# Attention with its 32 heads written out, and the division by the softmax sums moved into the next stage

## The chip, the core and the metric

The kernel runs on one core of a Trainium2 chip, as one launch. The metric is the device time of an execution in microseconds. Before the change three runs took 3051.09, 3047.03 and 3053.5 us; their median is 3051.09. A core has five engines that work side by side and meet through semaphores: TensorE (PE, the matrix products; PEld is its loading of weights), VectorE (DVE), ScalarE (ACT), GpSimd (POOL) and SyncE (SP, which here issues most DMA transfers). PE, DVE, ACT and POOL work on SBUF; PE writes its results to PSUM, which DVE and ACT can read and POOL can't.

## The reference

Two blocks with residual sums. First, cross attention: x (2 x 1024 tokens of 512) is normalized, q = x w_q, k and v come from a context of 2 x 2048 tokens, in 16 heads of 32:

```python
logits = jnp.einsum('bhqd,bhkd->bhqk', q, k) * SCALE
logits = logits + bias                  # (query number - key number) * w_rel[head]
attn = jax.nn.softmax(logits, axis=-1)
out = jnp.einsum('bhqk,bhkd->bhqd', attn, v)
return out.transpose(0, 2, 1, 3).reshape(B, Tq, EMBED_DIM) @ w_proj
```

Second, a layer of experts chosen by product keys: the normalized tokens give queries, which are normalized over the batch; for each of 8 query heads the best 8 of 128 x 128 experts are found, and each token's output is a weighted sum of 64 rows of a table, with weights from a dot product with 64 other rows.

## The kernel before

Four stages follow one another, with a barrier between two of them: `project` (q, k and v for all heads; q and k go to DRAM, v stays in SBUF), `attend` (the attention of 32 heads, which are 2 batches of 16), `mix` (output projection, residual sum, normalization, queries for the experts) and `experts`.

In `attend` a head has 2048 keys in 16 steps of 128, and all 1024 queries at a time. In a step n, PE computes the scores of 128 keys against 1024 queries (`scores`, two products of 512 columns, L647), ACT takes the exponential of them (L755) into one of eight buffers `pf`, PE adds the step's product of values and exponentials to the output in PSUM (`values`, L668). POOL adds the exponentials of two steps (`add_pair`, L590, 128x1024), and PE multiplies these pair sums by ones, which gives the softmax's sums (`sums`, L676). Output and sums lie in one PSUM bank `o_ps`: the first 256 columns are the output, the next 256 the sums, both with 32 rows for each quarter of the queries.

The exponentials need the row maxima of the scores beforehand. So in each step PE also computes two products for a later head (`maximum`, L619, 128 queries by 512 keys) into one of three PSUM banks `m_ps`, and DVE takes the maximum of each (L773). A bank is used again once DVE has read it. When a head's 32 are done (step 9), DVE makes the negative maximum in two parts (L789, L793), PE transposes these (`turn_maxima`, L638, once a head, in step 10), and SP carries the rows through DRAM into two rows of the queries (`move_maxima`), so that the product of the scores subtracts them.

At step 4 of a head DVE takes the output of the head before (`take_output`, L805): it waits until the last values and sums are in, transposes the bank in blocks of 32x32 into `ot` (L810), lets PE write the bank again, takes the reciprocal of the sums (L813) and multiplies (L814) into `ao`, which holds all heads. DVE works its instructions in order; the multiplication stands ahead of the maxima of step 4 and later.

On each engine the heads are written in one order: the first four are written out, then a loop of six turns over four heads (`Fori(1, NTURN - 1)`), then the last four; ACT loops over all but the first four, SP has its own loop. Inside a loop the number that a semaphore is waited for is worked out in registers, and the first three products of a turn wait for one free bank more than they need (`Ring.room`, L529).

In `mix`, POOL gathers the 16 heads' 32 values of 128 tokens into a row of 512 (`gather_heads`, L1023, 16 times, two buffers), PE transposes it (L1038), and the product with w_proj follows (L1048).

In `project`, a small table kc (6 rows of 2048, of which four are ones and two the negative numbers of the keys) is made on 16 partitions, 128 keys each, and stored to DRAM (`store_bias`, L220); `attend` loads it for each of its four buffers of keys.

Of the kernel before, what the change touches and what calls it, by code (L numbers as in the profile page):

```python
# [13 lines left out]
F32 = mybir.dt.float32  # L14
# [77 lines left out]
def project(nc, x, ctx_t, w_q, w_kv, w_rel, ident_in, qa_d, ka_d, bq_d, kc_d, v_all, ao):  # L92
# [6 lines left out]
    with ExitStack() as ctx:  # L99
# [24 lines left out]
        nj_int = sb("nj_int", [KT, P], I32)  # L124
        kc = sb("kc", [KT, KROWS - BIAS0, P])
# [64 lines left out]
        def _(sp):  # L190
# [50 lines left out]
        def _(pool):  # L241
# [14 lines left out]
            pool.iota(nj_int[:], pattern=[[-1, P]], base=0, channel_multiplier=-P).then_inc(iota_done, 1)  # L256
# [183 lines left out]
def attend(nc, qa_d, ka_d, bq_d, kc_d, m_d, v_all, ao, ident_in):  # L440
    with ExitStack() as ctx:
        sb, psum, sem = allocators(nc, ctx, "at")
        SLOTS = 4
        UNROLL = SLOTS
# [23 lines left out]
        ot = sb("ot", [P, 2, QT, DH])  # L468
# [4 lines left out]
        rsum = sb("rsum", [P, QT])  # L473
# [21 lines left out]
        ao_made = sem("ao_made")  # L495
# [11 lines left out]
        def has_maxima(u, n, last):  # L507
            return not last or u + ahead(n) < UNROLL

        def uses(u, n, first, last):  # L510

            for k in range(2):
                if has_maxima(u, n, last):
                    yield "max", product_of(n) + k
            if n == TURN_MAX and not (last and u == UNROLL - 1):
                yield "turn", 0

        class Ring:


            def __init__(self, base, shift=0):
                self.base, self.shift, self.n = base, shift, 0

            def next(self):

                self.n += 1
                return self.base + self.n, (self.shift + self.n - 1) % MB

            def room(self):  # L529

                return self.base + self.n + (0 if self.n > MB else 1)

# [3 lines left out]
        FIRST = sum(len(list(uses(u, n, True, False))) for u in range(UNROLL) for n in range(STEPS))  # L536
        TURN = sum(len(list(uses(u, n, False, False))) for u in range(UNROLL) for n in range(STEPS))
        SHIFT = 0
        assert FIRST % MB == 0 and TURN % MB == 0
        NTURN = NHEAD // UNROLL  # L540

# [3 lines left out]
        def _(sp):  # L545
# [23 lines left out]
            with sp.Fori(0, NTURN - 1) as r:  # L569
                for u in range(SLOTS):  # L570
                    move_maxima(r * SLOTS + u + 1, (u + 1) % SLOTS)

                    sp.wait_ge(s_full, r * (SLOTS * STEPS) + (u + 1) * STEPS)
                    load(r * SLOTS + u + SLOTS, u)
            for u in range(1, SLOTS):
                move_maxima(NHEAD - SLOTS + u, u)

        @block.gpsimd
        def _(pool):
# [13 lines left out]
            def head(j, u, first=False, last=False):  # L593
                for m in range(PAIRS):
                    add_pair(j, m)
                    if m == MAKE_V and not (first and u == 0) and not (last and u == UNROLL - 1):

                        pool.wait_ge(av_done, j * STEPS + PB)
                        make_v(j + 1, u + 1)
# [3 lines left out]
            for u in range(UNROLL):  # L603
                head(u, u, first=True)
            with pool.Fori(1, NTURN - 1) as r:
                for u in range(UNROLL):
                    head(r * UNROLL + u, u)
            for u in range(UNROLL):
                head(NHEAD - UNROLL + u, u, last=True)

        @block.tensor
        def _(pe):
            def maximum(i, u, k, room, bank):
# [4 lines left out]
                pe.wait_ge(m_free, room)  # L618
# [16 lines left out]
            def turn_maxima(i, room, bank):  # L635
                pe.wait_ge(mx_made, i + 1)
                pe.wait_ge(m_free, room)
                pe.transpose(m_ps[bank][0:2 * QT, 0:P], mx[:], ident[:]).then_inc(m_full, 1)  # L638
# [21 lines left out]
            def values(j, u, n):  # L660
# [6 lines left out]
                for s in range(QB):  # L667
                    last = pe.matmul(into(0, s), vs[u % 2][:, n, :], quarter(pf[n % PB], s),  # L668
# [11 lines left out]
            def products(j, u, t):  # L680
                for back, m in VALUES.get(t, []):
                    if not back or not isinstance(j, int) or j:
                        values(j - back, (u - back) % UNROLL, 2 * m)
                        values(j - back, (u - back) % UNROLL, 2 * m + 1)
                for back, m in SUMS.get(t, []):
                    if not back or not isinstance(j, int) or j:
                        sums(j - back, m)

            def ring_use(j, u, n, kind, k, ring):
                use, bank = ring.next()  # L690
                if kind == "max":
                    maximum(j + ahead(n), (u + ahead(n)) % SLOTS, k, ring.room(), bank)
                else:
                    turn_maxima(j + 1, ring.room(), bank)

            def head(j, u, ring, first=False, last=False):
                for t in range(PAIRS):
                    n = 2 * t
                    two = [(n + s, kind, k) for s in range(2) for kind, k in uses(u, n + s, first, last)]
                    for step, kind, k in two[:2]:  # L700
                        ring_use(j, u, step, kind, k, ring)
                    scores(j, u, n)
                    for step, kind, k in two[2:3]:
                        ring_use(j, u, step, kind, k, ring)
                    scores(j, u, n + 1)
                    for step, kind, k in two[3:]:
                        ring_use(j, u, step, kind, k, ring)
                    products(j, u, t)
# [29 lines left out]
            values(NHEAD - 1, UNROLL - 1, STEPS - 2)  # L738
            values(NHEAD - 1, UNROLL - 1, STEPS - 1)
# [4 lines left out]
        def _(act):  # L744
# [12 lines left out]
            for u in range(UNROLL):  # L757
                head(u)
            with act.Fori(1, NTURN) as r:
                for u in range(UNROLL):  # L760
                    head(r * UNROLL + u)

        @block.vector
        def _(vec):
# [40 lines left out]
            def take_output(j, chain):  # L805
# [3 lines left out]
                wait_count(vec, ao_made, j)  # L809
                chain.mark(vec.transpose(ot[:].rearrange("p s t c -> p (s t c)"), o_ps[:]))  # L810
                chain.settle()
                vec.sem_inc(out_taken, 1)
                chain.link(vec.reciprocal(rsum[:], ot[:, 1, :, 0]))  # L813
                vec.tensor_tensor(ao[:, bass.ds(j, 1), :, :].rearrange("p o q d -> p (o q) d"), ot[:, 0, :, :],  # L814
                                  rsum[:].unsqueeze(2).to_broadcast([P, QT, DH]), ALU.mult).then_inc(ao_made, 1)

            def head(j, u, ring, chain, first=False, last=False):
                for n in range(STEPS):
                    if n == FINISH and not (first and u == 0):
                        take_output(j - 1, chain)  # L820
                    makes_mx = n == MAX_END and not (last and u == UNROLL - 1)
                    used = None
                    for kind, k in uses(u, n, first, last):
                        before = ring.base + ring.n
                        use, bank = ring.next()
                        if kind == "max":
                            maximum(u + ahead(n), k, use, bank)
                            if makes_mx and used is None:
                                used = use
                                row_maximum(u + 1, before, chain)  # L830
                        else:
                            copy_maxima(j + 1, use, bank)
                    if makes_mx:
                        if used is None:
                            row_maximum(u + 1, ring.base + ring.n, chain)
# [15 lines left out]
            ring = Ring(BEFORE, SHIFT)  # L851
            for u in range(UNROLL):
                head(u, u, ring, chain, first=True)
            base = chain.n
            PER_TURN = UNROLL * (2 + 2)
            with vec.Fori(1, NTURN - 1) as r:
                ring = Ring(r * TURN + (BEFORE + FIRST - TURN))
                chain = Chain(vec, dve, r * PER_TURN + (base - PER_TURN))
                for u in range(UNROLL):
                    head(r * UNROLL + u, u, ring, chain)  # L860
                assert chain.n == PER_TURN
            ring = Ring(BEFORE + FIRST + (NTURN - 2) * TURN)
            chain = Chain(vec, dve, base + (NTURN - 2) * PER_TURN)
            for u in range(UNROLL):
                head(NHEAD - UNROLL + u, u, ring, chain, last=True)
# [8 lines left out]
def mix(nc, x, w_proj, w_q, ident_in, ao, x2_d, xn_d, q_d, mvq):  # L874
# [7 lines left out]
    with ExitStack() as ctx:  # L882
# [133 lines left out]
        def _(pool):  # L1016
            def gather_heads(c):
                for s in range(TPC):
# [4 lines left out]
                    pool.tensor_copy(at[s % 2][:].rearrange("p (h d) -> p h d", h=H),  # L1023
                                     src.rearrange("p h o d -> p h (o d)")).then_inc(at_made, 1)
# [570 lines left out]
def program(nc, x, ctx_t, w_q, w_kv, w_proj, w_rel, f_wq, gamma_t, beta_t, keys_t, table, ident, out):  # L1595
    with ExitStack() as ctx:
# [13 lines left out]
        with ExitStack() as values:  # L1610
            v_all = values.enter_context(nc.sbuf_tensor("v_all", [P, NHEAD, KT, DH], F32))
# [33 lines left out]
```

## Time and profile before

The profiled execution took 3048.42 us; its span from the first to the last instruction is 3046.3 us. The mean granted clock of PE is 0.913 of full speed.

| engine | busy us | share of the span |
|---|---|---|
| PE | 2527.5 | 83% |
| DVE | 1952.7 | 64% |
| POOL | 1664.5 | 55% |
| ACT | 1079.3 | 35% |

The stages follow from the lines at work: `project` until 243 us, the loads and first maxima of `attend` until about 307, the heads until 1307.3, `mix` until 1583.7, `experts` until the end. Busy shares are means over stages with different limits, so the stretch of a stage is what is to be read, not the page's mean. The chain that ended last, which the page follows back from the end, lies in `experts` alone (its rows go back to 1583.72 us), as the stages before end in barriers.

### The profile page before, as it was taken

To read this page: it belongs to the slowest core of one execution; us is meant where nothing else is said; L and a number is where in the kernel's file an instruction comes from. 1 tells how busy PE (TensorE), PEld (TensorE's weight loads), DVE (VectorE), ACT (ScalarE), POOL (GpSimd) and SP (SyncE) were. 2 spreads that over 40 slices of the span, in tenths; PEclk is the share of its full clock that TensorE was granted. 3 is DMA by queue.
4 is the path that set the end of the run, shared out by engine and by line. 5 is a ranking of instruction groups with operands and counts; after the bars stand their busy time and mean duration, and the time that the engine had idled before them with its cause. 6 is when DMAs were issued, how large, how long until landed. Compare 5 with 4: busy or idle time off the path is not lost. (4 is left out here: it accounts for less than half of the span.)

```text
span 3046.3 us, 43715 instructions
## 1 busy us (share of the span) xinstructions
PE 2527.5 (83%) x12832; PEld 1422.1 (47%) x12832; DVE 1952.7 (64%) x5660; ACT 1079.3 (35%) x2153; POOL 1664.5 (55%) x1343
## 2 busy tenths in 40 slices
PE   8997999889898899979985787777777777777777
PEld 6884555555555555547762333333333333333332
DVE  4335777777676677533337767677677767766774
ACT  3221544445444445532222233233323323323322
POOL 1111666556565656710007776666676776667674
PEclk9996999999999999989997898888898888889889
DMA  6633111211211211032319999999999999999996
GB/s 208 184 124 94 38 44 34 49 33 35 48 33 34 49 33 33 2 136 108 117 70 364 409 410 406 407 381 397 378 409 383 395 400 387 396 381 395 397 408 272
DMA packets 204757, 676.38 MB, mean 222 GB/s; under 512 B 24424, under 2 KB 26056, under 8 KB 199304
## 3 DMA queue, kind: packets, MB, share of 16 engines
q0 software_dynamic: 147456, 536.94, 44.7%
q1 hardware_dynamic: 57120, 137.13, 14.8%
q8 instruction: 101, 1.65, 0.2%
q14 instruction: 80, 0.66, 0.1%
HBM read 623.07 MB, written 50.91 MB: 221 GB/s over the span
## 5 line engine op out<-in xcount | busy, mean ns | idle before, releaser
L1361 PE MATMUL ex_acc<-ex_ring,ex_diag 128*128 128x512 f32 x2048 | 1027.8, 662 | 354.2 <-ACT ex_diag L1413 354.2
L1336 POOL DMA_INDIRECT ex_ring<-table,ex_idx x1024 | 988.3, 965 | 443.9 <-issue 319.1
L1536 DVE CUSTOM_DVE_ANT_0 ex_ring<-ex_ring,ex_xn 128x512 f32<-128x512 f32 x1024 | 641.2, 688 | 378.7 <-DMA ex_ring<-table,ex_idx 324.7
L1361 PEld LDWEIGHTS ex_acc<-ex_ring,ex_diag 128*128 128x128 f32 x2048 | 427.3, 214 | 934.0 <-issue 552.2
L590 POOL TENSOR_TENSOR at_pc<-at_pf 128x1024 f32<-128x1024 f32 x256 | 609.8, 2382 | 424.5 <-ACT at_pf L755 424.4
L773 DVE TENSOR_REDUCE at_mpart<-at_m_ps 128x1 f32<-128x512 f32 x978 | 614.4, 683 | 265.8 <-PE at_m_ps L619 264.7
L755 ACT ACTIVATE at_pf<-at_s_ps 128x1024 f32<-128x1024 f32 x512 | 497.0, 1021 | 556.0 <-PE at_s_ps L647 553.4
L619 PE MATMUL at_m_ps<-at_ka,at_qa 100*128 100x512 f32 x978 | 386.9, 441 | 85.5 <-DVE at_mpart L773 65.0
L1413 ACT ACTIVATE ex_diag<-ex_ident,ex_coef 128x128 f32<-128x128 f32 x1024 | 313.1, 388 | 319.1 <-DVE ex_coef L1555 311.6
L647 PE MATMUL at_s_ps<-at_qa,at_ka 102*128 102x512 f32 x1024 | 326.1, 405 | 0.3 <-ACT at_pf L755 0.3
L668 PE MATMUL at_o_ps<-at_pf,at_vs 128*32 128x256 f32 x4096 | 280.4, 399 | 0.0
L619 PEld LDWEIGHTS at_m_ps<-at_ka,at_qa 100*128 100x128 f32 x978 | 169.2, 193 | 232.0 <-DVE at_mpart L773 148.7
L1408 ACT ACTIVATE ex_th<-ex_arg 128x8 f32<-128x8 f32 x128 | 26.7, 209 | 674.9 <-DVE ex_arg L1544 674.9
L647 PEld LDWEIGHTS at_s_ps<-at_qa,at_ka 102*128 102x128 f32 x1024 | 195.6, 194 | 53.1 <-issue 3.3
L668 PEld LDWEIGHTS at_o_ps<-at_pf,at_vs 128*32 128x32 f32 x4096 | 113.5, 112 | 134.0 <-issue 83.3
L676 PE MATMUL at_o_ps<-at_pc,at_ones 128*32 128x256 f32 x2048 | 152.5, 381 | 0.9 <-POOL at_pc L590 0.9
L244 POOL TENSOR_TENSOR pj_ct_lo<-ao,pj_ct_hi 128x2048 fp32r<-128x2048 f32 x7 | 32.3, 4609 | 152.9 <-ACT pj_ct_hi L320 152.9
L1075 PE MATMUL mx_qp<-mx_xh,mx_wq_hi 128*128 128x512 f32 (+1 forms) x256 | 108.0, 422 | 1.4 <-DVE mx_xl L1165 1.4
L1023 POOL COPY mx_at<-ao 128x512 f32 (+1 forms) x16 | 10.7, 670 | 172.3 <-PE mx_tp L1038 169.7
L1184 DVE BATCH_NORM_STATS2 mx_stq<-mx_qs 128x512 f32 (+1 forms) x48 | 33.2, 692 | 109.1 <-ACT mx_qs L1128 109.1
L405 DVE SCALAR_TENSOR_TENSOR pj_lo<-pj_acc,pj_hi 128x512 fp32r<-128x512 f32 x48 | 33.0, 690 | 108.9 <-ACT pj_hi L330 108.6
L1075 PE MATMUL mx_qp<-mx_xh,mx_wq_lo 128*128 128x512 f32 (+1 forms) x256 | 101.0, 395 | 0.0
(134 smaller groups left out, 2257.5 us busy)
## 6 DMA issues: line engine op xcount, KB each, us to landing
at_ka<-ka_d SPq DMA_DIRECT2D x96, 256.0 KB
ex_ring<-table,ex_idx POOLq DMA_INDIRECT x1024, 7.3
at_qa<-qa_d SPq DMA_DIRECT2D x96, 128.0 KB
q_d<-mx_qs SPq DMA_DIRECT2D x12, 1024.0 KB, 4.0
ex_qt<-q_d SPq DMA_DIRECT2D x12, 1024.0 KB, 8.6
ao<-ctx_t SPq DMA_DIRECT2D x8, 1024.0 KB, 7.9
ka_d<-pj_hi SPq DMA_DIRECT2D x32, 256.0 KB, 2.9
ka_d<-pj_lo SPq DMA_DIRECT2D x32, 256.0 KB, 3.6
```

The source lines that it names most:

```text
L590: pool.tensor_tensor(pc[m % PC][:], pf[2 * m % PB][:], pf[(2 * m + 1) % PB][:], ALU.add).then_inc(pair_made, 1)
L619: pe.matmul(m_ps[bank][:], qa[u][0:MAX0, qt * P:(qt + 1) * P].bitcast(F32R), ka[u][0:MAX0, kc * CH:(kc + 1) * CH].bitcast(F32R), start=Tru ...
L647: last = pe.matmul(s_ps[n % 2][:, k * CH:(k + 1) * CH], ka[u][0:KROWS, n * P:(n + 1) * P].bitcast(F32R), qa[u][0:KROWS, k * CH:(k + 1) * C ...
L668: last = pe.matmul(into(0, s), vs[u % 2][:, n, :], quarter(pf[n % PB], s), start=(n == 0), stop=False)
L676: last = pe.matmul(into(1, s), ones[:], quarter(pc[m % PC], s), start=False, stop=(m == PAIRS - 1))
L755: act.activation(pf[n % PB][:], s_ps[n % 2][:], ACT.Exp).then_inc(exp_done, 1)
L773: vec.tensor_reduce(mpart[u % 2][:, k // KC, k % KC:k % KC + 1], m_ps[bank][:], AX.X, ALU.max)\
L1075: last = pe.matmul(qp[k % 4][:], w_part[:, d, k * P:(k + 1) * P].bitcast(F32R), x_part[:, bass.ds(c & 1, 1), d, :].rearrange("p o t -> p ( ...
L1336: pool.indirect_dma_start(ring[g % RG][:, k, :], None, table, bass.IndirectOffsetOnAxis(ap=idx[u][:, n:n + 1], axis=0),).then_inc(rows_in[ ...
L1361: last = pe.matmul(acc[u][:], diag[g % 2][k][:], ring[g % RG][:, k, D:EW], start=(g == 0 and k == 0), stop=(g == PH - 1 and k == TOPK - 1))
L1413: act.activation(diag[g % 2][k][:], ident[:], ACT.Copy, scale=coef[g % 2][:, k:k + 1]).then_inc(diag_made, 1)
L1536: chain.mark(vec.tensor_tensor_reduce(down, down, xn[u][:], 1.0, 0.0, ALU.mult, ALU.add, hid[g % 2][:, k:k + 1]))
```

## The change

`attend` gets no loop: on every engine the 32 heads are written out, with constant numbers for the waits, and each product of maxima waits for just the bank that it needs. `take_output` transposes output and sums by two instructions, the output straight into `ao`, the sums into a buffer `rt`; the reciprocals go into `rinv`, a buffer for all heads that lives until the end of `mix`; the multiplication is gone. `gather_heads` multiplies where it copied. And the table kc is made on 128 partitions, 16 keys each.

```diff
-        nj_int = sb("nj_int", [KT, P], I32)
-        kc = sb("kc", [KT, KROWS - BIAS0, P])
+        nj_int = sb("nj_int", [P, KT], I32)
+        kc = sb("kc", [P, KROWS - BIAS0, KT])
...
-                sp.dma_start(kc_d.rearrange("r (b t) -> b r t", t=P), kc[:]).then_inc(bias_out, 16)
+                sp.dma_start(kc_d.rearrange("r (b t) -> b r t", t=KT), kc[:]).then_inc(bias_out, 16)
...
-            for u in range(UNROLL):
-                head(u, u, first=True)
-            with pool.Fori(1, NTURN - 1) as r:
-                for u in range(UNROLL):
-                    head(r * UNROLL + u, u)
-            for u in range(UNROLL):
-                head(NHEAD - UNROLL + u, u, last=True)
+            for j in range(NHEAD):
+                head(j)
...
-            ring = Ring(BEFORE, SHIFT)
-            for u in range(UNROLL):
-                head(u, u, ring, first=True)
-            assert ring.n == FIRST
-            with pe.Fori(1, NTURN - 1) as r:
-                ring = Ring(r * TURN + (BEFORE + FIRST - TURN))
-                for u in range(UNROLL):
-                    head(r * UNROLL + u, u, ring)
-                assert ring.n == TURN
-            ring = Ring(BEFORE + FIRST + (NTURN - 2) * TURN)
-            for u in range(UNROLL):
-                head(NHEAD - UNROLL + u, u, ring, last=True)
...
+            ring = Ring(BEFORE)
+            for j in range(NHEAD):
+                head(j, ring)
...
                 vec.wait_ge(sum_done, j * PAIRS + PAIRS + PC)
                 vec.wait_ge(av_done, j * STEPS + STEPS + PB)
-                wait_count(vec, ao_made, j)
-                chain.mark(vec.transpose(ot[:].rearrange("p s t c -> p (s t c)"), o_ps[:]))
+                chain.mark(vec.transpose(ao[:, j, :, :].rearrange("p q d -> p (q d)"), o_ps[:, 0:QW]))
+                chain.mark(vec.transpose(rt[j % 2][:].rearrange("p q d -> p (q d)"), o_ps[:, QW:2 * QW]))
                 chain.settle()
                 vec.sem_inc(out_taken, 1)
-                chain.link(vec.reciprocal(rsum[:], ot[:, 1, :, 0]))
-                vec.tensor_tensor(ao[:, bass.ds(j, 1), :, :].rearrange("p o q d -> p (o q) d"), ot[:, 0, :, :],
-                                  rsum[:].unsqueeze(2).to_broadcast([P, QT, DH]), ALU.mult).then_inc(ao_made, 1)
-
-            def head(j, u, ring, chain, first=False, last=False):
+                chain.mark(vec.reciprocal(rinv[:, j, :], rt[j % 2][:, :, 0]))
+
+            def head(j, ring, chain):
...
                     src = ao[:, bass.ds((c // 2) * H, H), bass.ds((c & 1) * TPC + s, 1), :]
-                    pool.tensor_copy(at[s % 2][:].rearrange("p (h d) -> p h d", h=H),
-                                     src.rearrange("p h o d -> p h (o d)")).then_inc(at_made, 1)
+                    share = rinv[:, bass.ds((c // 2) * H, H), bass.ds((c & 1) * TPC + s, 1)]
+                    pool.tensor_tensor(at[s % 2][:].rearrange("p (h d) -> p h d", h=H),
+                                       src.rearrange("p h o d -> p h (o d)"),
+                                       share.to_broadcast([P, H, DH]), ALU.mult).then_inc(at_made, 1)
```

The loops of DVE, ACT and SP go in the same way.

## Rows read from the trace of the kernel before

**Rows 1.** L638; stretches: length, busy PE, PEld, DVE, ACT, POOL, clock, DMA share, GB/s
```profile
L638 PE MATMUL at_m_ps<-at_ident,at_mx x32: 272/273/380, 279.1 to 1273.3; 128*16 128x128 f32 x32
...
307.64:1273.30 965.66, 881.77 (x7706) 516.83 (x7705) 694.97 (x1168) 465.63 (x480) 591.72 (x270) 0.97 0.16 37
370.26:400.83 30.57, 28.55 (x258) 16.88 (x257) 23.10 (x40) 15.51 (x16) 19.70 (x10) 1.00 0.18 41
...
525.67:561.49 35.82, 30.09 (x259) 17.67 (x258) 23.34 (x40) 15.62 (x16) 19.71 (x10) 0.95 0.15 36
...
1211.92:1244.15 32.23, 30.12 (x258) 17.41 (x257) 23.17 (x40) 15.51 (x16) 19.74 (x10) 0.95 0.01 2
```

**Rows 2.** Waits of PE, 300 to 1280 us (us in total, times, longest)
```profile
PE at_m_ps L619 <- DVE at_mpart L773: 65.0, 30, 2.2
PE at_m_ps L619 <- issue: 18.8, 5, 4.0
```

**Rows 3.** Order of time, 386 to 391.5 us (start, us, instruction, idle before it)
```profile
386.86 0.71 DVE L810 STREAM_TRANSPOSE at_ot<-at_o_ps 128x512 f32<-128x512 f32 x1
387.14 0.62 PE L647 MATMUL at_s_ps<-at_qa,at_ka 102*128 102x512 f32 x2
387.18 2.37 POOL L590 TENSOR_TENSOR at_pc<-at_pf 128x1024 f32<-128x1024 f32 x1 [1.56 <-ACT at_pf L755]
387.60 0.40 PE L619 MATMUL at_m_ps<-at_ka,at_qa 100*128 100x512 f32 x1
387.71 0.21 DVE L813 RECIPROCAL at_rsum<-at_ot 128x8 f32<-128x8 f32 x1
...
387.83 0.63 PE L647 MATMUL at_s_ps<-at_qa,at_ka 102*128 102x512 f32 x2
387.95 1.87 DVE L814 TENSOR_TENSOR ao<-at_ot,at_rsum 128x256 f32<-128x256 f32 x1
...
389.75 1.87 DVE L773 TENSOR_REDUCE at_mpart<-at_m_ps 128x1 f32<-128x512 f32 x3
...
390.48 0.50 PE L619 MATMUL at_m_ps<-at_ka,at_qa 100*128 100x512 f32 x1 [2.02 <-DVE at_mpart L773]
```

**Rows 4.** Instructions on tile at_ot (ns min/median/max, first and last start)
```profile
L810 DVE STREAM_TRANSPOSE at_ot<-at_o_ps x32: 705/716/718, 324.2 to 1305.5; 128x512 f32<-128x512 f32 x32
...
L814 DVE TENSOR_TENSOR ao<-at_ot,at_rsum x32: 424/1908/2587, 325.3 to 1306.6; 128x256 f32 x24, 128x256 f32<-128x256 f32 x8
```

**Rows 5.** Order of time at the last two outputs, 1283 to 1307 us
```profile
1283.84 2.37 POOL L590 TENSOR_TENSOR at_pc<-at_pf 128x1024 f32<-128x1024 f32 x1 [0.18 <-ACT at_pf L755]
...
1285.82 0.72 DVE L810 STREAM_TRANSPOSE at_ot<-at_o_ps 128x512 f32<-128x512 f32 x1 [11.93 <-PE at_o_ps L676]
...
1306.64 0.42 DVE L814 TENSOR_TENSOR ao<-at_ot,at_rsum 128x256 f32<-128x256 f32 x1
```

**Rows 6.** Reductions by DVE from PSUM, of 512 and of 1024 elements
```profile
L773 DVE TENSOR_REDUCE at_mpart<-at_m_ps x978: 674/681/694, 290.3 to 1271.4; 128x1 f32<-128x512 f32 x196
...
L778 DVE TENSOR_REDUCE at_mpart<-at_s_ps x23: 1214/1224/1225, 258.3 to 288.1; 128x2 f32<-128x1024 f32 x23
```

**Rows 7.** The gathering, POOL's pair sums, PE's first transposes, and the last stages' stretches
```profile
L1023 POOL COPY mx_at<-ao x16: 609/615/1106, 1307.4 to 1487.2; 128x512 f32 x12, 128x512 f32<-128x512 f32 x4
...
L590 POOL TENSOR_TENSOR at_pc<-at_pf x256: 2337/2387/2570, 294.0 to 1302.4; 128x1024 f32<-128x1024 f32 x128
...
1309.62 1.11 PE L1038 MATMUL mx_tp<-mx_ident,mx_at 128*128 128x128 f32 x4 [4.15 <-DMA mx_ident<-ident]
...
1307.30:1583.70 276.40, 254.30 (x1024) 185.68 (x1024) 102.81 (x198) 66.75 (x118) 10.80 (x17) 0.95 0.29 111
1583.70:3046.30 1462.60, 1087.61 (x2560) 492.56 (x2560) 1016.75 (x4085) 441.77 (x1425) 988.33 (x1024) 0.87 0.98 386
```

**Rows 8.** DMA issues (KB each, us from issue to landing): the table, small pieces
```profile
pj_wr<-w_rel SPq DMA_DIRECT2D x8, 0.1 KB, 7.2
...
kc_d<-pj_kc SPq DMA_DIRECT2D x1, 48.0 KB, 2.3
```

More of the change, by code:

```diff
@@ L467, in attend @@
         pc = [sb(f"pc{u}", [P, TQ]) for u in range(PC)]
-        ot = sb("ot", [P, 2, QT, DH])
+        rt = [sb(f"rt{u}", [P, QT, DH]) for u in range(2)]
         mpart = [sb(f"mpart{u}", [P, QT, KC]) for u in range(2)]
@@ L505, in product_of, with uses, __init__ @@
             return 2 * (n - MAX_END) % NM
-        def has_maxima(u, n, last):
-            return not last or u + ahead(n) < UNROLL
-        def uses(u, n, first, last):
+        def uses(j, n):
             for k in range(2):
-                if has_maxima(u, n, last):
+                if j + ahead(n) < NHEAD:
                     yield "max", product_of(n) + k
-            if n == TURN_MAX and not (last and u == UNROLL - 1):
+            if n == TURN_MAX and j + 1 < NHEAD:
                 yield "turn", 0
         class Ring:
-            def __init__(self, base, shift=0):
-                self.base, self.shift, self.n = base, shift, 0
+            def __init__(self, base):
+                self.base, self.n = base, 0
             def next(self):
                 self.n += 1
-                return self.base + self.n, (self.shift + self.n - 1) % MB
-            def room(self):
-                return self.base + self.n + (0 if self.n > MB else 1)
+                return self.base + self.n, (self.n - 1) % MB
         EARLY = (NM, NM - 2 * MAX_END)
         BEFORE = sum(EARLY) // 2 + 1
[L536 to L540, printed above, removed]
         block = ctx.enter_context(nc.Block())
@@ L568, in _ @@
             move_maxima(0, 0)
[L569 to L576, printed above, removed]
+            for i in range(1, NHEAD):
+                move_maxima(i, i % SLOTS)
+                if i + SLOTS - 1 < NHEAD:
+                    sp.wait_ge(s_full, i * STEPS)
+                    load(i + SLOTS - 1, (i - 1) % SLOTS)
         @block.gpsimd
@@ L591, in add_pair, with head, maximum @@
                                    ALU.add).then_inc(pair_made, 1)
-            def head(j, u, first=False, last=False):
+            def head(j):
                 for m in range(PAIRS):
                     add_pair(j, m)
-                    if m == MAKE_V and not (first and u == 0) and not (last and u == UNROLL - 1):
+                    if m == MAKE_V and 0 < j < NHEAD - 1:
                         pool.wait_ge(av_done, j * STEPS + PB)
-                        make_v(j + 1, u + 1)
+                        make_v(j + 1, j + 1)
             make_v(0, 0)
             make_v(1, 1)
-            for u in range(UNROLL):
-                head(u, u, first=True)
-            with pool.Fori(1, NTURN - 1) as r:
-                for u in range(UNROLL):
-                    head(r * UNROLL + u, u)
-            for u in range(UNROLL):
-                head(NHEAD - UNROLL + u, u, last=True)
+            for j in range(NHEAD):
+                head(j)
         @block.tensor
         def _(pe):
-            def maximum(i, u, k, room, bank):
+            def maximum(i, u, k, use, bank):
                 qt, kc = k // KC, k % KC
@@ L667, in values @@
                 for s in range(QB):
-                    last = pe.matmul(into(0, s), vs[u % 2][:, n, :], quarter(pf[n % PB], s),
+                    last = pe.matmul(into(0, s), vs[j % 2][:, n, :], quarter(pf[n % PB], s),
                                      start=(n == 0), stop=False)
@@ L678, in sums, with products, ring_use, head @@
                 last.then_inc(sum_done, 1)
-            def products(j, u, t):
+            def products(j, t):
                 for back, m in VALUES.get(t, []):
-                    if not back or not isinstance(j, int) or j:
-                        values(j - back, (u - back) % UNROLL, 2 * m)
-                        values(j - back, (u - back) % UNROLL, 2 * m + 1)
+                    if j >= back:
+                        values(j - back, 2 * m)
+                        values(j - back, 2 * m + 1)
                 for back, m in SUMS.get(t, []):
-                    if not back or not isinstance(j, int) or j:
+                    if j >= back:
                         sums(j - back, m)
-            def ring_use(j, u, n, kind, k, ring):
+            def ring_use(j, n, kind, k, ring):
                 use, bank = ring.next()
                 if kind == "max":
-                    maximum(j + ahead(n), (u + ahead(n)) % SLOTS, k, ring.room(), bank)
+                    maximum(j + ahead(n), (j + ahead(n)) % SLOTS, k, use, bank)
                 else:
-                    turn_maxima(j + 1, ring.room(), bank)
-            def head(j, u, ring, first=False, last=False):
+                    turn_maxima(j + 1, use, bank)
+            def head(j, ring):
                 for t in range(PAIRS):
                     n = 2 * t
-                    two = [(n + s, kind, k) for s in range(2) for kind, k in uses(u, n + s, first, last)]
+                    two = [(n + s, kind, k) for s in range(2) for kind, k in uses(j, n + s)]
                     for step, kind, k in two[:2]:
-                        ring_use(j, u, step, kind, k, ring)
-                    scores(j, u, n)
+                        ring_use(j, step, kind, k, ring)
+                    scores(j, j % SLOTS, n)
                     for step, kind, k in two[2:3]:
-                        ring_use(j, u, step, kind, k, ring)
-                    scores(j, u, n + 1)
+                        ring_use(j, step, kind, k, ring)
+                    scores(j, j % SLOTS, n + 1)
                     for step, kind, k in two[3:]:
-                        ring_use(j, u, step, kind, k, ring)
-                    products(j, u, t)
+                        ring_use(j, step, kind, k, ring)
+                    products(j, t)
             pe.wait_ge(ident_in_s, 16)
@@ L755, in head @@
                     act.activation(pf[n % PB][:], s_ps[n % 2][:], ACT.Exp).then_inc(exp_done, 1)
[L757 to L761, printed above, removed]
+            for j in range(NHEAD):
+                head(j)
         @block.vector
@@ L826, in head @@
                         if kind == "max":
-                            maximum(u + ahead(n), k, use, bank)
+                            maximum(j + ahead(n), k, use, bank)
                             if makes_mx and used is None:
                                 used = use
-                                row_maximum(u + 1, before, chain)
+                                row_maximum(j + 1, before, chain)
                         else:
@@ L850, in _ @@
                     copy_maxima(0, use, 0, any_before=False)
[L851 to L865, printed above, removed]
+            ring = Ring(BEFORE)
+            for j in range(NHEAD):
+                head(j, ring, chain)
             take_output(NHEAD - 1, chain)
@@ L871, in kept_queries, with mix @@
     return ao[:].rearrange("p n q d -> p (n q d)").rearrange("p (c s t) -> p c s t", c=QC, s=TPC)
-def mix(nc, x, w_proj, w_q, ident_in, ao, x2_d, xn_d, q_d, mvq):
+def mix(nc, x, w_proj, w_q, ident_in, ao, rinv, x2_d, xn_d, q_d, mvq):
     with ExitStack() as ctx:
@@ L1609, in program @@
         ao = ctx.enter_context(nc.sbuf_tensor("ao", [P, NHEAD, QT, DH], F32))
-        with ExitStack() as values:
-            v_all = values.enter_context(nc.sbuf_tensor("v_all", [P, NHEAD, KT, DH], F32))
-            project(nc, x, ctx_t, w_q, w_kv, w_rel, ident, qa_d, ka_d, bq_d, kc_d, v_all, ao)
-            attend(nc, qa_d, ka_d, bq_d, kc_d, m_d, v_all, ao, ident)
-        mix(nc, x, w_proj, f_wq, ident, ao, x2_d, xn_d, q_d, mvq)
+        with ExitStack() as shares:
+            rinv = shares.enter_context(nc.sbuf_tensor("rinv", [P, NHEAD, QT], F32))
+            with ExitStack() as values:
+                v_all = values.enter_context(nc.sbuf_tensor("v_all", [P, NHEAD, KT, DH], F32))
+                project(nc, x, ctx_t, w_q, w_kv, w_rel, ident, qa_d, ka_d, bq_d, kc_d, v_all, ao)
+                attend(nc, qa_d, ka_d, bq_d, kc_d, m_d, v_all, ao, rinv, ident)
+            mix(nc, x, w_proj, f_wq, ident, ao, rinv, x2_d, xn_d, q_d, mvq)
         experts(nc, table, keys_t, gamma_t, beta_t, ident, mvq, x2_d, xn_d, q_d, kept_queries(ao), out)
```

27 lines of the change are left out of this document (12 added, 15 removed).

## The prediction

> **What bounds the kernel now.** I read the busy shares by stretch first, because the page's mean (PE 83%) covers four stages. The attention stage is the one that the change touches. Its heads are marked by a transpose that PE does once a head, L638, 32 times in all; the ends of the stretches in [rows 1] are starts of it. From the second of these to the last lie 30 head periods, 965.66 us, at a mean granted clock of 0.97. PE is busy for 881.77 of them, DVE for 694.97, POOL for 591.72, ACT for 465.63. So PE is the bound, and what can be won are its holes.
>
> The list of waits names them [rows 2]: 65.0 us in 30 waits for the running maxima that DVE takes (one a head, up to 2.2), and 18.8 us in 5 waits for nothing but issue (up to 4.0). Five is the number of times that the loop over four heads jumps back: it makes six turns. The single heads show what these cost in all. A head of the first four, which stand before the loop, takes 30.57 at clock 1.00; the one with the first jump back 35.82; and one after the loop, where nothing but the wait for DVE is in the way, 32.23 at clock 0.95 [rows 1]. A clock of 0.95 is a part of the stretch at 1.2 GHz instead of 2.4: PE loses more by its holes than the holes themselves.
>
> The order of time inside a straight head shows where the wait comes from [rows 3]. DVE transposes the finished output (0.71), takes the reciprocal of its sums (0.21), multiplies (1.87) and only then goes on with the maxima, at 389.75; PE's next product starts at 390.48, after 2.02 idle. The multiplication is slow because POOL is busy: it starts at 387.95, POOL's pair sum ends at 387.18 + 2.37 = 389.55, and the multiplication ends at 389.82. Over all heads it takes 424 to 2587 ns, median 1908 [rows 4]; the 0.42 is the very last one, when POOL has stopped [rows 5]. So some 1.45 of 1.87 is waiting for POOL.
>
> **Part 1: the output stays unnormalized.** It goes: the multiplication, and one link between it and the reciprocal. It comes: two transposes of half the size in place of one. What a half costs no row shows. Reductions from the same memory take 0.681 for 512 elements and 1.224 for 1024 [rows 6], that is 1.06 ns an element; a half transpose is then 0.714 - 256 x 1.06 ns = 0.44. Four reductions in a row take 0.6 each beyond the first's start, so neighbours overlap by some 0.08, and the pair takes 0.44 + 0.44 - 0.08 = 0.80. Bounds: 0.71 (no cost per instruction) to 1.43 (a half costs as much as a whole). I take 0.80, as the reductions are the nearest rows.
>
> From 386.86, where the transpose starts: 0.80, then the same 0.14 that lies before the reciprocal now, 0.21, and, 0.03 behind it as now, the maxima go on at about 388.05 instead of 389.75: 1.70 us earlier; with whole-price halves 1.08. PE wants its product at 387.83 + (387.60 - 387.14) = 388.29 and gets it at 390.48, 2.19 late. After the change it is 2.19 - 1.70 = 0.49 late. So the head is 28.87; bounds 28.38 (nothing late) and 30.57 - 1.08 = 29.49.
>
> Would the transposes, which now write the large result array themselves, wait for POOL as the multiplication does? One transpose, at 1285.82, starts while POOL is in a pair sum that ends at 1286.21, and takes 0.72 [rows 5]; all 32 lie between 705 and 718 [rows 4]. They don't wait. What is late next: the scores need the buffers that ACT empties, and ACT works 15.51 us of a head; the sums need POOL, 19.70; DVE works 23.10 now and 23.10 - 1.87 + 0.88 - 0.71 = 21.4 after [rows 1]. None comes near 28.87.
>
> **Part 2: no loops.** The five jumps back go, and with them register arithmetic before waits; so does the rule that the first three products of a turn wait for one bank more than they need. SP's loads and stores keep their order and their waits. That a head in straight code runs at 30.57 is seen before the loop [rows 1]; the loop's first turn, which is entered without a jump, has no issue wait either, as all five in [rows 2] are the jumps'. The low clock behind holes I expect to go too, since the holes do: the worst left is 0.49. So I take all periods at the straight value: 30 x 28.87 = 866.1 against 965.66, a gain of 99.6. Of it 30 x 1.70 = 51.0 is part 1; 965.66 - 30 x 30.57 = 48.6 is the jumps and the clock. Of the 48.6 the jumps' idle itself is 18.8 [rows 2]. If the clock fell all the same in the few heads where it falls without a jump (32.23 - 30.57 = 1.66), five of them would cost 8.
>
> **Part 3: the rest of attention.** The last head's output is the only one on the path: 0.42 less, 0.1 more for the halves: -0.3. The head after the last L638 is set by POOL's pair sums, which stay.
>
> **Part 4: the product in the mix.** 16 gatherings on POOL become multiplications of 128x512. They take 615 ns now; POOL's sum of 128x1024 takes 2387 [rows 7], so 1.2 is likely; bounds 0.6 and 2.4, as the operand is spread over 32 elements. In the mix PE is busy 254.30 of 276.40 us, POOL 10.80 [rows 7]. Only the first gathering has a reader waiting: it starts at 1307.4 and PE transposes at 1309.62, when its identity has come by DMA. At 1.2 it is done at 1308.6: nothing. At 2.4: 0.2 late. All others lie a tile ahead. I take 0; bounds 0 to 2.
>
> Here a rule speaks against the change. The longest gathering takes 1106 ns instead of 615 [rows 7]: something holds POOL up. The Trainium skill ("SBUF — State Buffer", section "Who interferes with whom") has it that a DVE instruction with two inputs in SBUF and a GpSimd instruction that reads SBUF exclude each other for the whole instruction. By it a longer POOL instruction could hold a DVE subtraction of the weights in the mix, at most by its own length; as an estimate 4 x 1.2 = 5 us in the first chunk in place of 0. The same rule is what the multiplication's 1.87 shows in attention; the traces agree there.
>
> **Part 5: the table of key positions** is made as 128 rows of 16 instead of 16 of 128, and stored once, in the projection, in 768 pieces instead of 96; attention is the first to read it. Landing takes 2.3 now; the load in smallest pieces takes 7.2 [rows 8]. Nobody waits: 0, at most 5 if the stores of keys queue behind it.
>
> **Sum.** 99.6 + 0.3 = 100 us less. The profiled execution took 3048.42 (span 3046.3 and 2.1 around it), so 2948.4; it lies 2.7 under the median of the three runs, 3051.09, and against that the time is **2951**.
>
> **Rivals.**
> Half transposes at the price of a whole: 30 x (30.57 - 29.49 ) = 32 in place of 51; gain 81, **2970**. For it: no row has a half. Against it: the reductions' slope [rows 6]. Chance 0.10.
>
> The gaps of the jumps come back in straight code: PE's instructions of four heads have to be brought up either way, and the gap is then one for each four heads, jump or none. The gain is part 1 alone, 51, **3000**. Against it: no issue wait outside the five jumps. Chance 0.06.
>
> The change doesn't do what it says: something else in the output step still waits for POOL (the transposes, now into the large array). Then only the 48.6 are won: **3002**. Against it: [rows 5]. Chance 0.04.
>
> Slower than before: bringing up straight code stalls PE once in every head, in the 24 heads that stood in the loop or behind it, each time by what the head with the jump pays, 35.82 - 30.57 = 5.25: 126 lost, 100 won, **3077**. It decides from 100 / 24 = 4.2 us a head. For it: a jump's gap shows that bringing up is dear where nothing covers it. Against it: the straight head of [rows 1] and the count of issue waits in [rows 2]. Chance 0.03. By the Trainium skill ("Runtime: NRT & Kernel Launch", section "Instruction fetch mechanics") the next block is brought while the present one runs, and a taken branch out of the held blocks breaks that; by its rule this rival falls.
>
> **How the numbers follow.** The likeliest, 0.75: 2951, by its bounds (28.38 and about 29.3 a head, the mix's 2, the table's 5, the clock's 8) 2936 to 2967. What is left, 0.02, I can't name. To hold 8 in 10 the range takes the first rival in and leaves the others: 2934 to 2978. A measurement of this kernel can tell about 0.2%, 6 us, from no change. Faster by more than that: the first four cases and most of the unnamed, 0.96; within it 0.01; slower 0.03.
>
> **What would show it.** In the changed trace: the multiplication gone from DVE; two transposes of about 0.44 a head; PE's wait for the maxima down from 65.0 to some 15 (a wait of 0.3 to 0.5 a head, or too short to be listed); no issue waits of 3 to 4 us on PE; granted clock 1.00 from the second L638 to the last, and 866 us between them; POOL's gatherings at some 1.2 with PE's first transposes no later after the stage's start. Wrong it would be if the 30 periods took more than 885, or if what they lose came back in the mix or behind it, where I expect 276 and 1463 us as now [rows 7].

## The result, and the profile after

Four runs of the changed kernel have a median of 2933.79 us (2932.91 to 2935.42), four of the kernel before 3049.06. The ratio is 0.9619, with a 95% interval from 0.9603 to 0.9635: 115 us less. The profiled execution took 2932.91 (span 2931.1); against its counterpart of before, 3048.42, that is 115.5. The prediction had 100 less and 2951, with a range that starts at 2934: the median lies 0.2 us below it.

Busy time by stretch of the changed kernel: from the second to the last once-a-head transpose, then one head, the mix, the experts (columns as in [rows 1]):

```profile
306.96:1166.02 859.06, 854.80 (x7706) 505.26 (x7705) 636.18 (x1168) 465.15 (x480) 585.38 (x270) 1.00 0.17 41
364.34:393.02 28.68, 28.54 (x258) 16.88 (x257) 21.25 (x40) 15.51 (x16) 19.57 (x10) 1.00 0.19 44
...
1199.50:1474.60 275.10, 252.97 (x1024) 184.79 (x1024) 102.02 (x198) 66.49 (x118) 18.26 (x17) 0.96 0.29 111
1474.60:2931.10 1456.50, 1071.50 (x2560) 487.91 (x2560) 1017.20 (x4085) 441.73 (x1425) 982.61 (x1024) 0.87 0.99 387
```

The 30 head periods take 859.06 us where they took 965.66, at a clock of 1.00 where it was 0.97, and PE is busy for 854.80 of them. The mix is 1.3 shorter than in [rows 7], the experts, of which no line was changed, 6.1. PE's waits from 300 to 1190 us are one row; both of [rows 2] are gone:

```profile
PE at_s_ps L623 <- ACT at_pf L722: 0.2, 1, 0.2
```

The order of time in a head, which answers to [rows 3] (start, us, instruction):

```profile
380.93 0.44 DVE L773 STREAM_TRANSPOSE ao<-at_o_ps 128x256 f32<-128x256 f32 x1
...
381.29 0.41 DVE L774 STREAM_TRANSPOSE at_rt<-at_o_ps 128x256 f32<-128x256 f32 x1
...
381.85 0.20 DVE L777 RECIPROCAL rinv<-at_rt 128x8 f32<-128x8 f32 x1
...
381.90 0.62 PE L623 MATMUL at_s_ps<-at_qa,at_ka 102*128 102x512 f32 x2
381.97 2.44 DVE L737 TENSOR_REDUCE at_mpart<-at_m_ps 128x1 f32<-128x512 f32 x4
382.67 0.49 PE L595 MATMUL at_m_ps<-at_ka,at_qa 100*128 100x512 f32 x1
```

The maxima go on 1.04 us after the first transpose starts; before it was 2.89, forecast were 1.19. PE's product comes at 382.67 instead of 381.90 + 0.46 = 382.36: 0.31 late, not 0.49. The gathering in the mix, now a multiplication, in ns (min/median/max), against 609/615/1106 in [rows 7]:

```profile
L974 POOL TENSOR_TENSOR mx_at<-ao,rinv x16: 1071/1078/1433, 1199.6 to 1378.1; 128x512 f32 x12, 128x512 f32<-128x512 f32 x4
```

### The profile page after: what moved, and what is told of

Read it like the earlier page. It is cut to its first block and busy times, and to the rows that moved or that the text cites. A ratio compares the mean times of both kernels' runs of the same rounds, so it can differ in the third digit from the quotient of the medians.

```text
span 2931.1 us, 40008 instructions
## 1 busy us (share of the span) xinstructions
PE 2483.0 (85%) x12832; PEld 1405.1 (48%) x12832; DVE 1890.2 (64%) x5660; ACT 1078.4 (37%) x2153; POOL 1659.6 (57%) x1343
## 5 line engine op out<-in xcount | busy, mean ns | idle before, releaser
L1313 PE MATMUL ex_acc<-ex_ring,ex_diag 128*128 128x512 f32 x2048 | 1010.1, 653 | 364.6 <-ACT ex_diag L1365 364.6
L595 PE MATMUL at_m_ps<-at_ka,at_qa 100*128 100x512 f32 x978 | 378.4, 432 | 5.9 <-DVE at_mpart L742 1.5
L644 PE MATMUL at_o_ps<-at_pf,at_vs 128*32 128x256 f32 x4096 | 267.4, 384 | 0.0
L974 POOL TENSOR_TENSOR mx_at<-ao,rinv 128x512 f32 (+1 forms) x16 | 18.1, 1135 | 163.7 <-PE mx_tp L990 161.5
```

Of the source, the lines that this page charges most:

```text
L595: pe.matmul(m_ps[bank][:], qa[u][0:MAX0, qt * P:(qt + 1) * P].bitcast(F32R), ka[u][0:MAX0, kc * CH:(kc + 1) * CH].bitcast(F32R), start=Tru ...
L644: last = pe.matmul(into(0, s), vs[j % 2][:, n, :], quarter(pf[n % PB], s), start=(n == 0), stop=False)
L1313: last = pe.matmul(acc[u][:], diag[g % 2][k][:], ring[g % RG][:, k, D:EW], start=(g == 0 and k == 0), stop=(g == PH - 1 and k == TOPK - 1))
```

## The experiments

**The multiplication without POOL's part in it.** The kernel before, with the reciprocals in PSUM:

```diff
-                wait_count(vec, ao_made, j)
+                wait_count(vec, out_taken, j + 1)
...
-                vec.sem_inc(out_taken, 1)
-                chain.link(vec.reciprocal(rsum[:], ot[:, 1, :, 0]))
+                chain.link(vec.reciprocal(o_ps[:, QW:QW + QT], ot[:, 1, :, 0]))
...
-                                  rsum[:].unsqueeze(2).to_broadcast([P, QT, DH]), ALU.mult).then_inc(ao_made, 1)
+                                  o_ps[:, QW:QW + QT].unsqueeze(2).to_broadcast([P, QT, DH]), ALU.mult).then_inc(out_taken, 1)
```

> The kernel before, loops and all; only the reciprocals of the sums are written into the free half of the output's PSUM bank, so that the multiplication has one input in SBUF and one in PSUM, and PE gets the bank back after it. Theory (the multiplication waits for POOL's pair sum since both read SBUF by a way that they share): it takes 0.4 to 0.5 us in every head instead of 1.9, the waits for the maxima fall from 65 to 10 to 25 us, 1.4 to 1.5 us a head, time 2995 to 3010. Rival (it is slow for its shape, a factor spread over 32 elements, or for its writing into the large array): 1.9 stays and the time stays within 6 us of before.

Its median is 2984.81, ratio 0.98 (0.9783 to 0.9816), 10 us below the range expected. The multiplication of this kernel (ns), and PE's waits for the maxima from 300 to 1260 us:

```profile
L811 DVE TENSOR_TENSOR ao<-at_ot,at_o_ps x32: 420/422/422, 325.3 to 1244.1; 128x256 f32 x24, 128x256 f32<-128x256 f32 x8
...
PE at_m_ps L617 <- DVE at_mpart L771: 15.7, 27, 0.6
```

The same shape, written to the same place, takes 0.42 in all 32 heads; [rows 4] had 1.908 as its median. So neither its shape nor its place made it slow. It was slow for having both inputs in SBUF while POOL worked there: with POOL at rest it takes 0.42 as well [rows 5]. By the Trainium skill ("SBUF — State Buffer", section "Who interferes with whom") a DVE instruction with two SBUF inputs contends with a GpSimd instruction that reads SBUF; this trace agrees. The gain, some 62 us, is more than the 49 that the holes lost (65.0 to 15.7): part of the low clock goes with them.

**One half of the change without the other.** First the output unnormalized, DVE written out, PE and the other engines with their loops:

```diff
-            with vec.Fori(1, NTURN - 1) as r:
...
+            for j in range(NHEAD):
+                head(j, j % UNROLL, ring, chain, first=j < UNROLL, last=j >= NHEAD - UNROLL)
...
+                chain.mark(vec.transpose(ao[:, j, :, :].rearrange("p q d -> p (q d)"), o_ps[:, 0:QW]))
```

> Output unnormalized and the product in the mix as in the change, DVE's heads written out, but PE, ACT, POOL and SP keep their loops. Theory (wait and jump are two separate costs; the low clock follows holes in PE's work): PE's 30 waits for the maxima vanish, its 5 issue waits of 3.5 to 4.0 us stay; the 30 head periods take 859 + 5 x 5.2 to 6.2 = 885 to 890 us, the time is 2960 to 2965. Rival 1 (the slow clock in heads without a jump belongs to the loops too): all 48.6 us of jumps and clock stay, 908 us and 2982. Rival 2 (the multiplication is not what delayed the maxima): over 950 us.

Then everything written out, but with `take_output` and `gather_heads` of before:

```diff
+            for j in range(NHEAD):
+                head(j, ring)
...
                 vec.tensor_tensor(ao[:, bass.ds(j, 1), :, :].rearrange("p o q d -> p (o q) d"), ot[:, 0, :, :],
                                   rsum[:].unsqueeze(2).to_broadcast([P, QT, DH]), ALU.mult).then_inc(ao_made, 1)
```

> All heads written out as in the change, but the output is still multiplied on DVE as before, and the mix copies. Theory: no issue waits; 30 waits for the maxima of 2.0 each, some 60 us; heads of 30.5 us at full clock, 1.5 to 1.7 more where the clock falls after the hole, so 30 periods of 914 to 932 and a time of 2990 to 3007. Rival 1 (gaps of the jumps come back in straight code): issue waits again, 945 or more. Rival 2 (clock falls only by jumps): 914 sharp at clock 1.00. The experts' stage: if its 6 us less come from where DVE's loop lies in memory, its jump back takes another time here than 5.5 us; if from the change itself, it stays at 1462 here.

And the kernel before with PE's heads alone written out:

```diff
-            with pe.Fori(1, NTURN - 1) as r:
...
+            for j in range(NHEAD):
+                head(j, j % UNROLL, ring, first=j < UNROLL, last=j >= NHEAD - UNROLL)
```

> The kernel before, with PE's heads alone written out; DVE, ACT, POOL and SP keep their loops, and the multiplication stays. Theory (the jump is dear on PE alone): issue waits gone, the 30 periods as with all engines straight, 915 to 936 (up to 0.16 a head for register arithmetic on DVE), time 2995 to 3015. Rival (other engines' jumps cost as much, PE only shows it): 945 or more, time 3025 or more.

Medians: 2965.33 (ratio 0.9737, 0.9721 to 0.9753), 3008.51 (0.988, 0.9864 to 0.9897) and 3007.69 (0.9879, 0.9861 to 0.9897). The first of the three: PE's wait, and the 30 periods:

```profile
PE at_m_ps L617 <- issue: 18.4, 5, 3.8
...
306.75:1197.10 890.35, 867.62 (x7705) 510.62 (x7703) 637.48 (x1168) 465.67 (x480) 586.74 (x270) 0.98 0.17 40
```

The second: PE's wait, the 30 periods, and one stretch around a hole:

```profile
PE at_m_ps L597 <- DVE at_mpart L739: 60.7, 30, 2.0
...
307.39:1242.55 935.16, 874.42 (x7706) 512.47 (x7705) 692.48 (x1168) 465.07 (x480) 590.37 (x270) 0.98 0.16 38
...
461.10:494.60 33.50, 31.48 (x267) 18.20 (x269) 24.42 (x42) 16.43 (x18) 20.98 (x10) 0.95 0.16 37
```

The third, the same two:

```profile
PE at_m_ps L619 <- DVE at_mpart L764: 65.0, 30, 2.2
...
307.10:1228.28 921.18, 856.20 (x7705) 505.74 (x7704) 693.10 (x1168) 465.13 (x480) 592.20 (x270) 1.00 0.16 38
```

Each half removes its own wait and leaves the other's row nearly as it was (18.4 for 18.8, 60.7 for 65.0). In the 30 periods the multiplication is worth 965.66 - 890.35 = 75.3 with the jumps in place and 935.16 - 859.06 = 76.1 without; the jumps are worth 890.35 - 859.06 = 31.3 without the holes. The third run shows that PE's jump is the dear one: with the loops of DVE, ACT, POOL and SP still there no issue wait is left on PE. Straight code brought none in any run, so the rivals of gaps for each four heads and of gaps in each head fall. (That three products of a turn waited for one bank more goes with PE's loop in all these runs and isn't told apart from its jumps; the profile puts the waits to issue.)

The clock is less simple than forecast. The second run has no jump, and 9 of its 30 periods are long all the same, 32.2 to 33.4 us where the others take 30.57 (the last one 29.04). Each time the clock falls in a hole of 2.0 us, or at most 0.5 us behind it; the row of 33.50 us above is no period but a stretch around one such hole. So the rival "the clock falls only by jumps" falls. Four of the nine lose 2.9 us, more than the 1.5 to 1.7 expected, and the run ends a little above its range. But the third has holes of 2.2, longer ones, and its clock is 1.00: one period of 32.00, the rest near 30.7. Even that may not hold for all its executions: the profiled one is of the two that took 3003.4 and 3003.5 us at a mean clock of 0.923 and 0.926; the two others took 3011.9 and 3012.3 at 0.918. A hole in PE's work can bring the level of 1.2 GHz and needn't; what decides it among holes of one size, these runs don't show.

**Why the experts got shorter.** In the traces DVE's loop in the experts jumps back five times; from the jump to the next instruction go 6.11 to 6.32 us before and 5.45 to 5.56 after. DVE's issue waits from 1600 to 2900 us, before and after:

```profile
DVE ex_ring L1536 <- issue: 53.8, 17, 6.6
...
DVE ex_ring L1488 <- issue: 32.0, 12, 5.8
```

The five waits more of before are a second gap of 4.0 to 4.1 us in each turn, some 5 us behind the jump. Two runs were to move that loop by empty instructions on DVE:

```diff
+            for _ in range(85):
+                vec.nop()
```

> The changed kernel with 85 empty instructions on DVE while it waits for the first loads of attention; nothing else moves but where DVE's later instructions lie. Theory (the experts' 6 us less came from where DVE's loop lies in memory): the 5 jumps of DVE's loop in the experts, 6.1 to 6.3 us before and 5.4 to 5.7 in the three kernels with DVE's heads written out, take another time here, somewhere between 4.8 and 6.8, and the experts' stage goes along with it by five times the difference or more. Rival (the place is nothing; what counts is that DVE ran no loop in attention): jumps of 5.4 to 5.7 and a stage of 1455 to 1457.

> As the run before, with 170 empty instructions. Theory: a third value of the jump, again with the stage going along. Rival: 5.4 to 5.7 and 1455 to 1457 once more.

They tell nothing of that: DVE's stream holds none of them, so both are the changed kernel once more. 2934.68 and 2931.61 us, heads of 28.69, stages of the experts of 1456.6 and 1454.8 show how well it repeats. With instructions that stay:

```diff
+            for i in range(64):
+                vec.memset(pad[:, i:i + 1], 0.0)
```

> The changed kernel with 64 one-column fills by DVE into a buffer of their own while it waits for the first loads of attention (the empty instructions of the two runs with 85 and 170 left no trace in DVE's stream, so those were the changed kernel once more). Theory (place of DVE's loop in memory): its 5 jumps in the experts take another time than 5.4 to 5.7, and the stage goes along. Rival (place is nothing): 5.4 to 5.7, stage 1454.5 to 1457.

> As the run before, with 128 fills. Theory: a third value of the jump. Rival: 5.4 to 5.7 once more.

2940.92 and 2933.12 us in one run each. The experts' stage of the first, then of the second:

```profile
1475.90:2939.10 1463.20, 1085.13 (x2560) 491.87 (x2560) 1017.30 (x4085) 441.74 (x1425) 994.62 (x1024) 0.86 0.98 385
```

```profile
1475.40:2931.30 1455.90, 1070.23 (x2560) 486.69 (x2560) 1016.42 (x4085) 441.79 (x1425) 984.49 (x1024) 0.87 0.99 387
```

By 64 fills the stage is back at 1463.2, the jumps take 6.10 to 6.28, and a second gap in each turn is back too, here of some 1.6 us:

```profile
DVE ex_hid L1491 <- issue: 8.1, 5, 1.7
```

By 128 it is 1455.9 with jumps of 5.47 to 5.70, where a third value was expected, and there is no second gap. The fills themselves run 1200 us earlier. So the 6 us are where DVE's code of the experts comes to lie, as far as one execution each can show it; writing out the heads moved it by chance. The same sorts the other runs: 1464.5 and 1461.3, with jumps of 6.12 to 6.31, where DVE kept its loop in attention (PE alone written out; reciprocals in PSUM), 1455.1 and 1455.4, with jumps of 5.45 to 5.72, where it didn't. The 1455.1 is the run that kept the multiplication, so the new output step isn't the cause; of what that run's expectation had named, other jumps or a stage of 1462, neither came. The jumps' own difference is 5 x 0.7 = 3.5; the stage doesn't follow the second gap's length (4.1 us with 1462.6, 1.6 with 1463.2, none with 1461.3), and how the rest comes about is open.

**Is there more?** First the reciprocal two steps later:

```diff
+                    if n == FINISH + 2 and j:
+                        take_sums(j - 1, chain)
```

> The changed kernel with the reciprocal of the sums taken two steps later, where DVE has slack. Theory (PE's product is still 0.31 us late in each head because DVE's output step stands before the maxima): DVE goes on 0.12 us sooner, a head takes 28.57 instead of 28.69, the 30 periods 855.5 instead of 859.1, the time some 3.5 us less than 2933.8. Rival (PE is at its own rate already and the 0.31 is its own): 28.69 stays.

2931.57 us; a head takes 28.61, less than the 28.69 of the changed kernel and more than the 28.57 expected. So the product was late, and still is. Then the output step taken apart around a maximum:

```diff
+                            if n == FINISH and j:
+                                (take_sums(j - 1, chain) if place == 0 else give_back(chain))
```

> The changed kernel with DVE's output step taken apart: the output's transpose before the first maximum of step 4, the sums' transpose behind it, PE gets the bank back after the second maximum, the reciprocal is taken two steps later. Theory (PE's product is 0.31 us late since the whole step stands before one maximum): the first maximum comes 0.36 late instead of 1.04, PE is late no more, a head takes 28.38, 30 periods 850, the time is 9 us under the changed kernel's. Rival (the late reciprocal had won 0.08 of 0.12 only, so PE is near its own rate; or the values now wait for the bank): 28.5 or more.

2920.68 us, ratio 0.9579 (0.9561 to 0.9596): 13 less than the changed kernel, where 9 were expected. Its 30 periods:

```profile
307.28:1154.50 847.22, 847.22 (x7706) 505.31 (x7704) 633.79 (x1168) 465.22 (x480) 585.33 (x270) 1.00 0.17 42
```

PE is busy all the time and has no wait at all; a head is 28.29, a little under the 28.38 taken as the floor. Then DVE's part of the experts written out, in the changed kernel:

```diff
-            with vec.Fori(1, NT // 2 - 1) as r:
...
+            for t in range(2, NT - 2):
+                tile(t, t % 2, chain)
```

> The changed kernel with DVE's part of the experts written out for all 16 tiles; the other engines keep their loops there. Theory (DVE's jumps of 5.5 us stand on the path of the experts for a part): the five gaps go, the stage of 1456.5 gets 8 to 27 us shorter, the time is 2907 to 2926. Rival (rows of the table arrive at their own rate and cover the gaps): the stage stays within 4 us of 1456.5.

2921.41 us, ratio 0.9572 (0.9542 to 0.9603). The experts' stage:

```profile
1474.50:2916.60 1442.10, 1078.18 (x2560) 490.12 (x2560) 1013.15 (x4085) 442.31 (x1425) 991.21 (x1024) 0.87 0.99 391
```

14.4 less, of 5 x 5.5 = 27.5 us of jumps: if the jumps are all that went, about half of their time stood on the path. Both together:

> Both things that gained, put together: the output step taken apart, and DVE's part of the experts written out. Theory (they lie in different stages and add up): 30 periods of 850, an experts' stage of 1440 to 1444, time 2909 to 2914. Rival (what attention wins is lost to the experts' rows): 2917 or more.

2910.4 us, ratio 0.9545 (0.953 to 0.956), faster than both kernels. From just behind the second transpose to a little past the last, and the experts' stage:

```profile
306.90:1157.00 850.10, 850.10 (x7735) 506.96 (x7734) 633.72 (x1168) 467.15 (x482) 587.95 (x272) 1.00 0.18 41
...
1465.00:2909.60 1444.60, 1084.57 (x2560) 492.22 (x2560) 1013.03 (x4085) 442.34 (x1425) 990.33 (x1024) 0.87 0.99 390
```

The first row reaches a little beyond the periods, which take 847.22 here too. The second starts 1.3 us later than the mark used for the stage in the other runs (the issue of the load of ex_keys); from that mark it takes 1445.9, more than the 1440 to 1444 expected. The two gains add up, but for 2 to 4 us in the experts.

## Why the prediction was wrong

In attention the mechanisms were the right ones and sizes were not; outside it one term was taken as unchanged, and it changed. The 15.5 us between 100 and 115.5 are 7.0 in the heads, 6.1 in the experts, 1.3 in the mix, 0.7 ahead of attention, and 0.4 in the tail and around the span. The other 1.8 between 2951 and 2933.79 come from the profiled executions, which lie 2.7 under the median of the three runs before and 0.9 under that after.

- **Part 1, the length of the output step.** The halves take 0.44 and 0.41, 0.77 together against 0.80; that estimate held. This is one step that failed: the maxima were to go on 1.19 behind the transpose's start and go on after 1.04. Mis-sized was what follows the halves: the next maximum starts 0.12 behind the reciprocal's start, where 0.21 + 0.03 was taken from the gap before the multiplication, an instruction that had to wait for the reciprocal. 28.69 instead of 28.87 makes 0.18 x 30 = 5.4. The other 1.5 come from taking 30 equal periods: the last one is shorter, here 27.16.
- **Part 2, what the jumps are worth.** The split was 51.0 and 48.6. The runs give 75.3 for the multiplication and then 31.3 for the jumps; the sum hid it, as the low clock behind the holes was counted to the jumps' side. How much the jumps are worth with the holes left moves with the clock: 30.5 by the second run of the three (965.66 - 935.16), 44.5 by the third (965.66 - 921.18). Straight code without gaps, and the clock at 1.00 from end to end, came as forecast.
- **Experts "as now".** This is the other step that failed: the term was put at nothing. 1463 was taken over since no line of the stage changes; the stage became 1456.5, and the runs with fills put that to where DVE's code in it came to lie. No rival had weighed it. The range had room for the 7.0 in the heads, as it reached down to 28.38 a head, and none for a change in the experts; without the 6.1 the time would be 2939.9 and inside.
- **Part 4, the mix.** 1.08 a gathering against 1.2, and no reader late. The 1.3 less need no cause of their own: the stage takes 274.6 to 276.6 in the kernels that still copy there. The 5 us reckoned for a DVE subtraction held by POOL didn't come.
- **Part 5, the table.** Landing went from 2.3 to 2.6, far from 7.2. What had not been priced is that DVE makes the table in shorter instructions: its fill falls from 0.70 to 0.14, its two copies by 0.04 each, and PE's wait for DVE in the projection from 1.4 to 0.8. Whether the 0.7 ahead of attention are that stays open, as one kernel's executions differ by more there: the two with empty instructions reach the second transpose at 306.77 and 308.04, the changed kernel at 306.96.
- **The rivals.** Whole-price halves, gaps in straight code and a wait for POOL by the transposes: none showed. The transposes into the large array take 0.44 to 0.45 in all 32 heads.

## What to carry to other kernels

Where an engine idles once a period, look at who stands before the work that it waits for in that engine's order, and at what that instruction itself waits for: 1.5 of the multiplication's 1.9 us were POOL's, and an operand in PSUM alone won 62 us. A loop whose jump leaves a gap on the bounding engine is worth writing out, and so is one on an engine that is busy two thirds of the time, when its gap lies on a path. Writing out code in one stage can move the time of a later stage whose lines stay as they are, here by 6 us; leave room in the range for that, in either direction.

## What the runs showed of the hardware that was not expected

DVE's jump back took about 5.5 us in the changed kernel, 6.2 with 64 instructions more far ahead of the loop and 5.6 with 128, one execution each; the stage around it took 1456.5, 1463.2 and 1455.9. With the longer jumps a second gap can come in each turn, of 4.1 us in the kernel before and 1.6 with the 64. Holes of 2.0 us in PE's work, one a head, brought the low clock in 9 of 30 heads in one kernel; holes of 2.2 in one of 30 in the profiled execution of another.
